# Turning a unit's exponentials three entries behind its scores, and weighing one step later, in the last attention of an audio tower

## The chip, the cores and the metric

The kernel runs on one core of a Trainium2 chip, as one program in one launch. The metric is the device time of the program in microseconds (us); lower is better. The engines are TensorE (PE, with PEld for its weight loads), VectorE (DVE), ScalarE (ACT), GpSimd (POOL) and SyncE (SP), which issues the DMAs. Each engine works through its own queue in order, and the engines wait for each other on semaphores.

## The reference

Four batches of 750 frames of 128 features go through a tower of four layers, each an attention and a feed-forward part. Convolving with a context of 3 leaves T = 748 tokens. The change lies in the last attention, which has 8 heads of 128:

```python
q = proj(Wq) / scale
kk_ = proj(Wk) / scale
v = proj(Wv)
dot = jnp.einsum('bhtd,bhsd->bhts', q, kk_)
causal = jnp.tril(jnp.ones((t, t), dtype=bool))
dot = jnp.where(causal[None, None], dot, -jnp.inf)
attn = jax.nn.softmax(dot, axis=-1)
out = jnp.einsum('bhts,bhsd->bhtd', attn, v)
out = out.transpose(0, 2, 1, 3).reshape(b, t, h * k)
return out @ Wo.T
```

Ahead of it, in the third layer, stands an additive attention, with a tanh for every pair of a query and a key; behind it the last feed-forward part.

## The kernel before

The program has a front part, a long run over experts (up to about 3,100 us), and a tail. The tail does the third and fourth layer for the four batches in four kinds of part: part 0 is the additive attention and a pooling with gates, part 1 the third layer's feed-forward, part 2 the last attention, part 3 the last feed-forward. Batch b uses lane b % 2 of buffers. `tail_order` writes the order out: part 2 of batch b - 1 is woven with part 0 of batch b, then part 3 of b - 1 with part 1 of b; the last batch's parts 2 and 3 stand alone. `woven` places each step at the middle of its share of its part's cost, by hand-given costs (`last_attention_cost` for the last attention), and sorts. Every engine walks the same list `TAIL`, and does its own share of each step.

**The last attention.** Its list `LAST` has 64 entries: for each head e six scores, one for each tile u of 128 query tokens (a unit), and among them the next head's "query" and "value", which form the head's query and its values:

```python
for u in (5, 3, 4, 0):
    out.append(("score", e, u))
if e + 1 < E:
    out.append(("query", e + 1, None))
out.append(("score", e, 1))
if e + 1 < E:
    out.append(("value", e + 1, None))
out.append(("score", e, 2))
```

So head e has the entries 8e + 2 (unit 5) to 8e + 9 (unit 2): units 5, 3, 4, 0, the query, unit 1, the values, unit 2. Unit u has u + 1 tiles of keys, 128(u + 1) of them and 748 at most. Step i does a share of three entries at once:

- PE first weighs unit i - 3 (L1543): for each tile of keys, turned exponentials times values, summed in the heads' bank. It waits for DVE's copy of the first three turned tiles (semaphore `taken0`) and, for a unit of more than three, for ACT's copy of the others (`taken1`). Then it turns the first three tiles of unit i - 2 (L1557, `spread(0)`), after the wait for that unit's exponentials (`slot_done`). Then it forms entry i: scores (L1579 and the mask, L1584), query (L1568) or values (L1572), after a wait for the entry i - 2 to have left the same score slot; entries take two slots in turns. Last it turns the other tiles of unit i - 2 (`spread(1)`), into the same one bank, after DVE's copy of the first three.
- DVE adds the weighed heads of unit i - 3, divided by the sum, to the hidden state (L2546, L2549), copies the first turned tiles of unit i - 2 out (L2555), and takes the maximum of the scores of entry i and its negative (L2563, L2565).
- ACT copies the other turned tiles of unit i - 2 out (L1953), then takes the exponentials of entry i with their sum (L1964), or copies the query (L1971) or the values (L1973) out.

A lane has two buffers of exponentials (`probs`) and one of turned ones (`probsT`).

**The additive attention beside it.** For each of its tiles of queries u there are four quarters, steps `("add", u, q)`. In each ACT takes four tanh of 128x748 (L1914), in quarter 1 of u > 0 with the softmax exponentials of the tile before among them (L1898). PE sums the tanh into the scores (L1419) in quarters 0, 2 and 3, with products (L1408) and turning (L1428) in quarter 2, and turning and weighing (L1433) in quarter 3; in quarter 1 of u > 0 it does nothing. DVE takes a maximum in quarter 0 (L2460), and copies turned tiles in quarters 2 and 3. After the last tile follow a pooling (steps `("pool", 0)` to 2) and its gate (`("gate", 0)` and 1), small work of DVE in the main.

Of the kernel before, what the change touches and what calls it, by code (L numbers as in the profile page):

```python
# [29 lines left out]
P = 128  # L30
# [4 lines left out]
E = 8  # L35
# [364 lines left out]

def slot_of(entry):
    return Y_SLOT if entry[0] == "score" and causal_keys(entry[2]) <= 512 else X_SLOT


def last_entry(i):
    return LAST[i] if 0 <= i < len(LAST) else (None, None, None)
# [7 lines left out]
def last_attention_cost(i):  # L414
    tiles = [last_entry(i - lag)[2] for lag in (0, 2, 3)]
    fill, spread, weigh = (0 if u is None else u + 1 for u in tiles)
    more = {"query": 1.4, "value": 1.2}.get(last_entry(i)[0], 0.2)
    return more + 0.22 * fill + 0.16 * spread + 0.25 * weigh
# [6 lines left out]
def tail_steps(b, part):  # L425
# [18 lines left out]
    if part == 2:  # L444
        return [(("last", i), last_attention_cost(i)) for i in range(len(LAST) + 3)]
# [71 lines left out]
def audio_tower(nc, A, per_turn):  # L517

    with ExitStack() as ctx:
# [138 lines left out]
        def flat(ap):  # L658
            return ap[:, :, :].rearrange("p t d -> p (t d)")
# [62 lines left out]
        HEADS_BANK, SPREAD_BANK = 3, 4  # L722

# [248 lines left out]
        def _(pe):  # L972
# [393 lines left out]
            def tail():  # L1366
# [154 lines left out]
                def last(lane, k, i):  # L1521
# [7 lines left out]
                    def slot_done(entry):  # L1529

                        pe.wait_ge(S[f"slot_done_{k}"], base["slot", k] + entry + 1)

                    what, e, u = last_entry(i - 3)
                    if what == "score":
                        tiles = u + 1
                        if LAST_UNIT[i - 3]:
                            pe.wait_ge(S[f"heads_done_{k}"], n.take(f"heads_done_{k}"))
                        slot_done(LAST_AT["value", e, None])
                        taken(k)
                        if tiles > 3:  # L1540
                            pe.wait_ge(S[f"taken1_{k}"], n.take(f"taken1_{k}"))
                        for j in range(tiles):
                            mm = pe.matmul(ps[:, HEADS_BANK, 0:D], lane.probsT[:, j, :], lane.V[e % 2][:, j, :],  # L1543
                                           start=(j == 0), stop=(j == tiles - 1))
                        mm.then_inc(S[f"heads_ready_{k}"], 1)

                    def spread(half):
                        what, e, u = last_entry(i - 2)
                        if what != "score" or u < 3 * half:
                            return  # L1550
                        if half == 0:
                            slot_done(i - 2)
                        else:

                            pe.wait_ge(S[f"taken0_{k}"], n.now(f"taken0_{k}") + 1)
                        for j in range(3 * half, min(3 * half + 3, u + 1)):
                            mm = pe.transpose(ps[:, SPREAD_BANK, (j % 3) * P:(j % 3 + 1) * P],  # L1557
                                              lane.probs[LAST_UNIT[i - 2] % 2][:, j * P:(j + 1) * P], ident)
                        mm.then_inc(S[f"spread{half}_{k}"], 1)

                    spread(0)
# [27 lines left out]
                    spread(1)  # L1589
                    if i == len(LAST) + 2:  # L1590
                        n.take(f"heads_done_{k}")
# [68 lines left out]
        def _(act):  # L1660
# [212 lines left out]
            def tail():  # L1873
# [75 lines left out]
                def last(lane, k, i):  # L1949
                    what, e, u = last_entry(i - 2)  # L1950
                    if what == "score" and u >= 3:
                        act.wait_ge(S[f"spread1_{k}"], n.take(f"spread1_{k}"))
                        act.activation(flat(lane.probsT[:, 3:u + 1, :]), ps[:, SPREAD_BANK, 0:(u - 2) * P], ACT.Copy)\  # L1953
                            .then_inc(S[f"taken1_{k}"], 1)
# [5 lines left out]
                    if what == "score":  # L1960
                        unit, keys = LAST_UNIT[i], causal_keys(u)
                        at = unit % 2
                        act.wait_ge(S[f"max_ready_{k}"], n.take(f"max_ready_{k}"))
                        act.activation(cut(lane.probs[at][:, 0:keys], keys), slot_ap(entry, keys), ACT.Exp,  # L1964
                                       bias=lane.neg_top[:, at:at + 1], scale=float(D) ** -0.5,
                                       accum_out=lane.total[:, unit % 4:unit % 4 + 1]).then_inc(S[f"slot_done_{k}"], 1)
                        return
# [48 lines left out]
        def _(v):  # L2016
# [383 lines left out]
            def tail():  # L2400
# [140 lines left out]
                def last(lane, k, i):  # L2541
                    what, e, u = last_entry(i - 3)
                    if what == "score":
                        unit = LAST_UNIT[i - 3]
# [6 lines left out]
                    what, e, u = last_entry(i - 2)  # L2551
                    if what == "score":
                        tiles = min(3, u + 1)
                        v.wait_ge(S[f"spread0_{k}"], n.take(f"spread0_{k}"))
                        v.tensor_copy(flat(lane.probsT[:, 0:tiles, :]), ps[:, SPREAD_BANK, 0:tiles * P])\  # L2555
                            .then_inc(S[f"taken0_{k}"], 1)
# [10 lines left out]
                    if i == len(LAST) + 2:  # L2567
                        v.drain()
# [166 lines left out]
```

## Time and profile before

| what | value |
|---|---|
| time, median of 3 runs | 4616.09 us (4615.9 to 4616.59) |
| time of the profiled execution | 4617.71 us |
| its span, first to last instruction | 4615.9 us |
| mean granted clock of TensorE | 0.946 |
| PE busy | 4177.5 us (91%) |
| DVE busy | 2783.5 us (60%) |
| ACT busy | 2903.9 us (63%) |
| POOL busy | 693.1 us (15%) |

The span is that of the profiled execution, which has a time of its own. Busy times of PE are of pipelined instructions whose ends are modelled, so one that does not wait begins before the one ahead of it has ended. In the rows below, a number in brackets is the time for which the engine sat idle before the instruction, with the engine, the tile and the line that ended it.

### The profile page before, as it was taken

What the parts mean: (1) busy time and instruction counts of PE and PEld (TensorE: products, weight loads), DVE (VectorE), ACT (ScalarE), POOL (GpSimd) and SP (SyncE); (2) the same over time, 40 slices, a digit from 0 to 9 for tenths busy, and PEclk for the clock granted to TensorE, in tenths of its full rate; (3) what the DMA queues carried; (4) which work ended last, traced back from release to release, by engine and by line L of the source; (5) the groups of instructions that cost most, each with busy time, mean ns of one, the idle gap of its engine ahead of it and who ended that gap; (6) DMA issues with size and microseconds to landing.
All of it is one profiled execution on the core that took longest, in us unless ns stands there. A gap on an engine that the chain in (4) does not pass through costs nothing.

```text
span 4615.9 us, 66988 instructions
## 1 busy us (share of the span) xinstructions
PE 4177.5 (91%) x24723; PEld 2308.0 (50%) x24723; DVE 2783.5 (60%) x6451; ACT 2903.9 (63%) x6181; POOL 693.1 (15%) x466
## 2 busy tenths in 40 slices
PE   6788679999999999999999999868889888988988
PEld 4455434444444444444444444335556555555565
DVE  5655567777777777777777777522452344344244
ACT  1222247777777787777777777674665574474533
POOL 0000112222222222222222222100000000000000
PEclk9868779999999999999999999989999999999999
DMA  2000043324242424334242424000000000000000
GB/s 108 1 28 0 23 47 48 51 41 63 38 65 39 53 45 50 59 43 57 39 60 49 53 39 51 24 31 28 32 1 23 21 1 14 27 1 5 23 4 4
DMA packets 94421, 160.48 MB, mean 35 GB/s; under 512 B 18272, under 2 KB 75024, under 8 KB 93712
## 3 DMA queue, kind: packets, MB, share of 16 engines
q1 hardware_dynamic: 94096, 156.20, 20.3%
q8 instruction: 198, 3.24, 0.3%
q14 instruction: 127, 1.04, 0.1%
HBM read 74.04 MB, written 7.82 MB: 18 GB/s over the span
## 4 chain that ended last, share of the span: by engine, by line
PE 76%; DVE 9%; ACT 6%; issue 6%; DVEq 2%; POOL 1%; DMA 1%; POOLq 0%; PEld 0%; PEldq 0%; SPq 0%; ACTq 0%
PE ps L1131 12%; PE ps L1167 12%; PE ps L1487 11%; PE ps L1141 10%; PE ps L1201 4%; PE ps L1210 3%; PE ps L1122 2%; PE ps L1543 2%; PE ps L1018 2%; PE ps L1419 2%; PE ps L1579 2%; DVE peaks L2180 2%; PE ps L1230 2%; PE ps L1003 1%; PE ps L1031 1%
## 5 line engine op out<-in xcount | busy, mean ns | idle before, releaser
L2180 DVE TENSOR_REDUCE peaks<-ps 128x1 f32<-128x748 f32 (+1 forms) x1536 | 1408.9, 934 | 480.8 <-PE ps L1141 458.4
L1750 ACT ACTIVATE masked<-ps 128x384 f32<-128x384 f32 (+3 forms) x1536 | 683.5, 486 | 193.8 <-PE ps L1131 181.6
L1750 ACT ACTIVATE probs<-ps 128x384 f32<-128x384 f32 (+1 forms) x1536 | 663.2, 484 | 73.8 <-PE ps L1131 73.4
L892 POOL TENSOR_TENSOR rstd<-var,minus_half 128x6 f32<-128x6 f32 x104 | 138.3, 1329 | 2899.9 <-DVE var L2413 1510.2
L1131 PE MATMUL ps<-shared 98*128 98x384 bf16 (+3 forms) x1536 | 447.2, 327 | 4.4 <-ACT probs L1750 1.7
L1131 PE MATMUL ps<-q_stack,k_stack 98*128 98x384 bf16 (+3 forms) x1536 | 449.7, 328 | 1.0
L1141 PE MATMUL ps<-k_stack,q_stack 96*128 96x374 bf16 (+1 forms) x1536 | 380.5, 329 | 36.1 <-DMA k_stack<-parts 21.9
L1141 PE MATMUL ps<-shared 96*128 96x374 bf16 (+1 forms) x1536 | 372.2, 323 | 7.4 <-DVE peaks L2180 6.5
L1131 PEld LDWEIGHTS ps<-shared 98*128 98x128 bf16 (+1 forms) x1536 | 148.0, 103 | 336.4 <-ACT masked L1750 125.9
L1131 PEld LDWEIGHTS ps<-q_stack,k_stack 98*128 98x128 bf16 (+1 forms) x1536 | 149.6, 103 | 328.4 <-ACT masked L1750 121.2
L1141 PEld LDWEIGHTS ps<-k_stack,q_stack 96*128 96x128 bf16 (+1 forms) x1536 | 154.6, 105 | 158.5 <-DVE peaks L2180 43.1
L1141 PEld LDWEIGHTS ps<-shared 96*128 96x128 bf16 (+1 forms) x1536 | 155.7, 104 | 116.6 <-issue 38.5
L1201 PE MATMUL ps<-attT,wr 128*128 128x364 f32 (+1 forms) x512 | 208.4, 491 | 2.7
L1878 ACT ACTIVATE hid<-ps,wts 128x384 f32<-128x384 f32 (+1 forms) x256 | 146.3, 573 | 63.7 <-PE ps L1487 52.4
L1210 PE MATMUL ps<-hid,wr 128*128 128x364 f32 (+1 forms) x512 | 171.1, 477 | 0.0
L1487 PE MATMUL ps<-hid,wts 128*128 128x364 f32 (+1 forms) x512 | 169.5, 478 | 0.0
L1791 ACT ACTIVATE hid<-ps,wr 128x384 f32<-128x384 f32 (+1 forms) x256 | 139.9, 572 | 44.0 <-PE ps L1201 40.7
L1167 PE MATMUL ps<-masked,shared 128*32 128x384 f32 (+3 forms) x1536 | 160.5, 490 | 0.6 <-ACT masked L1750 0.6
L1167 PE MATMUL ps<-probs,V 128*32 128x384 f32 (+1 forms) x1536 | 160.5, 490 | 0.0
L1167 PE MATMUL ps<-masked,V 128*32 128x384 f32 (+3 forms) x1536 | 160.5, 490 | 0.0
L1167 PE MATMUL ps<-probs,shared 128*32 128x384 f32 (+1 forms) x1536 | 160.5, 490 | 0.0
L1487 PEld LDWEIGHTS ps<-hid,wts 128*128 128x128 f32 x512 | 96.8, 190 | 62.1
(550 smaller groups left out, 7670.8 us busy)
## 6 DMA issues: line engine op xcount, KB each, us to landing
shared<-parts SPq DMA_DIRECT2D x192, 187.0 KB, 9.2
wr<-in_l SPq DMA_DIRECT2D x32, 580.5 KB, 3.6
q_stack<-parts SPq DMA_DIRECT2D x96, 187.0 KB, 8.0
k_stack<-parts SPq DMA_DIRECT2D x96, 187.0 KB, 10.0
wts<-in_l SPq DMA_DIRECT2D x32, 514.5 KB, 3.5
wrow<-in_l_rows SPq DMA_DIRECT2D x32, 320.0 KB, 4.2
wq<-in_l SPq DMA_DIRECT2D x32, 192.0 KB, 3.4
const<-in_const SPq DMA_DIRECT2D x1, 4202.5 KB, 12.3
```

The costliest lines, as they stand in the source:

```text
L892: pool.tensor_tensor(lane.rstd, lane.var, minus_half[:, :], ALU.pow).then_inc(S["rstd_ready"], 1)
L1018: mm = pe.matmul(ps[:, 4 + t % 4, 0:width], lhs, rhs, start=(i == 0), stop=(i == len(terms) - 1))
L1131: pe.matmul(out[0:m, 0:hi - lo], k_stack[k][0:STACK + SHIFT, head, j * P:j * P + m], q_stack[k][0:STACK + SHIFT, head, lo:hi], start=True, ...
L1141: mm = pe.matmul(out[0:m, a, 0:T // 2], q_stack[k][0:STACK, head, j * P:j * P + m], k_stack[k][0:STACK, head, a * T // 2:(a + 1) * T // 2] ...
L1167: mm = pe.matmul(ps[at:at + PLACE, 6, 0:hi - lo], V32[x % 2][0:m, j, head, :], probs_ring(SIDE * b + i)[0:m, 0:hi - lo], start=(j == 0), s ...
L1201: pe.matmul(out[:, 0:hi - lo], wr[:, WR_UP + f * P:WR_UP + (f + 1) * P], attT[:, lo:hi], start=True, stop=True).then_inc(S["ring_ready"], 1)
L1210: mm = pe.matmul(out[:, 0:hi - lo], wr[:, WR_DOWN + f * P:WR_DOWN + (f + 1) * P], hid[:, f, lo:hi], start=(f == 0), stop=(f == FT - 1))
L1487: mm = pe.matmul(ps[:, bank, 0:hi - lo], w, rhs[:, lo:hi], start=(c == 0), stop=(c == len(terms) - 1))
L1750: act.activation(probs_ring(u)[0:m, 0:hi - lo], src[0:m, 0:hi - lo], ACT.Exp, scale=float(HD) ** -0.5).then_inc(S["ring_done"], 1)
L1791: act.activation(dst[:, lo:hi], src[:, 0:hi - lo], ACT.Gelu, bias=wr[:, bias:bias + 1])\
L1878: act.activation(dst, src, func, **more).then_inc(S[f"feat_done_{k}"], 1)
L2180: v.tensor_reduce(peaks[0:m, g, j, head:head + 1], src[0:m, :, 0:T // 2], XY, ALU.max)\
```

## The change

Two lags get names: a unit's exponentials are turned three entries behind its scores (before: two), and weighed four behind (before: three). The second half of a unit's turning is issued in front of the step's scores, no longer behind them. A third buffer of exponentials and a second of turned ones, in room of the weights' tensor that is free then, serve both lanes. DVE copies the first turned tiles before it adds the weighed heads. The attention has 68 steps in place of 67, and the costs by which the two parts are woven go by the new lags.

```diff
+SPREAD_LAG, WEIGH_LAG = 3, 4
...
 def last_attention_cost(i):
-    tiles = [last_entry(i - lag)[2] for lag in (0, 2, 3)]
+    tiles = [last_entry(i - lag)[2] for lag in (0, SPREAD_LAG, WEIGH_LAG)]
...
-        return [(("last", i), last_attention_cost(i)) for i in range(len(LAST) + 3)]
+        return [(("last", i), last_attention_cost(i)) for i in range(len(LAST) + WEIGH_LAG)]
...
+        SPARE = E * W4_END + P - E * W4_END % P
+        more_probsT = tokens(shared[:, SPARE:SPARE + TP])
+        more_probs = shared[:, SPARE + TP:SPARE + 2 * TP]
+
+        def last_probs(lane, i):
+            return (*lane.probs, more_probs)[LAST_UNIT[i] % 3]
+
+        def last_probsT(lane, i):
+            return (lane.probsT, more_probsT)[LAST_UNIT[i] % 2]
...
-                    what, e, u = last_entry(i - 3)
+                    at = i - SPREAD_LAG
+                    turned_tiles = last_entry(at)[2] + 1 if last_entry(at)[0] == "score" else 0
+
+                    def spread(half):
+                        for j in range(3 * half, min(3 * half + 3, turned_tiles)):
+                            mm = pe.transpose(ps[:, SPREAD_BANK, (j % 3) * P:(j % 3 + 1) * P],
+                                              last_probs(lane, at)[:, j * P:(j + 1) * P], ident)
+                        mm.then_inc(S[f"spread{half}_{k}"], 1)
+
+
+                    what, e, u = last_entry(i - WEIGH_LAG)
+                    if what == "score" and u < 3:
+                        taken(k)
+                    elif what == "score":
+                        pe.wait_ge(S[f"taken1_{k}"], n.take(f"taken1_{k}"))
+                    if turned_tiles:
+                        slot_done(at)
+                        spread(0)
                     if what == "score":
                         tiles = u + 1
-                        if LAST_UNIT[i - 3]:
+                        if LAST_UNIT[i - WEIGH_LAG]:
                             pe.wait_ge(S[f"heads_done_{k}"], n.take(f"heads_done_{k}"))
                         slot_done(LAST_AT["value", e, None])
+                        for j in range(tiles):
+                            mm = pe.matmul(ps[:, HEADS_BANK, 0:D], last_probsT(lane, i - WEIGH_LAG)[:, j, :],
+                                           lane.V[e % 2][:, j, :], start=(j == 0), stop=(j == tiles - 1))
+                        mm.then_inc(S[f"heads_ready_{k}"], 1)
+                    if turned_tiles > 3:
+
                         taken(k)
-                        if tiles > 3:
-                            pe.wait_ge(S[f"taken1_{k}"], n.take(f"taken1_{k}"))
-                        for j in range(tiles):
...
-                    spread(0)
+                        spread(1)
                     what, e, u = entry = last_entry(i)
...
                     if what is not None:
                         mm.then_inc(S[f"slot_ready_{k}"], 1)
                         n.take(f"slot_done_{k}")
-                    spread(1)
...
                 def last(lane, k, i):
-                    what, e, u = last_entry(i - 2)
+                    what, e, u = last_entry(i - SPREAD_LAG)
                     if what == "score" and u >= 3:
                         act.wait_ge(S[f"spread1_{k}"], n.take(f"spread1_{k}"))
...
                 def last(lane, k, i):
-                    what, e, u = last_entry(i - 3)
+                    what, e, u = last_entry(i - SPREAD_LAG)
                     if what == "score":
-                        unit = LAST_UNIT[i - 3]
+                        tiles = min(3, u + 1)
+                        v.wait_ge(S[f"spread0_{k}"], n.take(f"spread0_{k}"))
+                        v.tensor_copy(flat(last_probsT(lane, i - SPREAD_LAG)[:, 0:tiles, :]),
+                                      ps[:, SPREAD_BANK, 0:tiles * P]).then_inc(S[f"taken0_{k}"], 1)
+                    what, e, u = last_entry(i - WEIGH_LAG)
+                    if what == "score":
+                        unit = LAST_UNIT[i - WEIGH_LAG]
                         rtotal = lane.rtotal[:, unit % 2:unit % 2 + 1]
                         v.reciprocal(rtotal, lane.total[:, unit % 4:unit % 4 + 1])
                         v.drain()
```

## Rows read from the trace of the kernel before

**Rows 1.** Stretches of the last attention: length, busy time (instructions) of each engine.

```profile
core 0: us, PE busy (x) PEld busy (x) DVE busy (x) ACT busy (x) POOL busy (x), PEclk, DMA share, GB/s
3245.00:3481.00 236.00, 197.74 (x1359) 134.65 (x1359) 112.35 (x353) 142.07 (x265) 2.08 (x2) 0.96 0.03 11
...
4009.00:4246.00 237.00, 199.46 (x1357) 135.94 (x1358) 112.19 (x353) 141.78 (x265) 1.73 (x2) 0.95 0.02 5
4391.00:4550.00 159.00, 131.10 (x805) 98.25 (x804) 78.76 (x246) 55.50 (x144) 0.00 (x0) 0.97 0.00 1
```

**Rows 2.** Waits of PE in the lone stretch (4391 to 4550): total, times, longest.

```profile
PE ps L1543 <- ACT parts L1953: 13.6, 24, 0.7
PE ps L1543 <- DVE parts L2555: 5.8, 9, 1.2
PE ps L1557 <- DVE parts L2555: 3.1, 9, 0.4
```

**Rows 3.** One head of the lone stretch in order of time: start, duration, engine.

```profile
4434.82 1.43 PE L1579 MATMUL ps<-k_stack,q_stack 128*128 128x374 f32 x4
...
4436.08 0.21 PE L1584 MATMUL ps<-maskb,identb 128*128 128x108 bf16 x1
...
4438.11 0.91 PE L1543 MATMUL ps<-y,parts 128*128 128x128 f32 x6 [0.56 <-DVE parts L2555]
4438.32 0.19 ACT L1964 ACTIVATION_READ_ACCUMULATOR parts<-ps,wrow 128x1 f32 x1
...
4438.85 0.49 PE L1557 MATMUL ps<-const,parts 128*128 128x128 f32 x3
...
4439.18 1.24 PE L1579 MATMUL ps<-k_stack,q_stack 128*128 128x320 f32 x4
4439.38 0.56 DVE L2555 COPY parts<-ps 128x384 f32<-128x384 f32 x1
...
4440.26 0.22 PE L1584 MATMUL ps<-maskb,identb 128*128 128x128 bf16 x1
...
4440.32 0.50 PE L1557 MATMUL ps<-const,parts 128*128 128x128 f32 x3
4440.52 0.82 DVE L2563 TENSOR_REDUCE wrow<-ps 128x1 f32<-128x640 f32 x1 [0.58 <-PE ps L1584]
4440.85 0.49 ACT L1953 ACTIVATE parts<-ps 128x384 f32<-128x384 f32 x1 [1.24 <-PE ps L1557]
...
4441.48 1.58 PE L1543 MATMUL ps<-q_stack,parts 128*128 128x128 f32 x12 [0.67 <-ACT parts L1953]
4441.49 0.15 DVE L2546 RECIPROCAL wrow<-wrow 128x1 f32<-128x1 f32 x1
...
4453.56 1.42 PE L1579 MATMUL ps<-k_stack,q_stack 128*128 128x374 f32 x4
```

**Rows 4.** Waits of PE in the third woven stretch (4009 to 4246).

```profile
PE ps L1543 <- ACT probsT L1953: 8.2, 11, 1.8
PE ps L1557 <- DVE probsT L2555: 6.7, 9, 3.3
PE ps L1543 <- DVE probsT L2555: 5.4, 3, 3.8
PE ps L1557 <- ACT probs L1964: 4.8, 3, 2.7
PE ps L1579 <- ACT x L1973: 2.7, 1, 2.7
PE ps L1428 <- ACT parts L1898: 2.4, 1, 2.4
```

**Rows 5.** The same woven stretch in order of time, around a copy of values.

```profile
4092.65 1.72 ACT L1914 ACTIVATE hid<-q_stack,wr 128x748 f32<-128x748 f32 x2
...
4095.12 1.72 ACT L1914 ACTIVATE hid<-q_stack,wr 128x748 f32<-128x748 f32 x2
...
4096.74 0.80 ACT L1973 ACTIVATE x<-ps 128x768 f32<-128x768 f32 x1
...
4097.59 1.52 PE L1579 MATMUL ps<-xnT,QT 128*128 128x374 f32 x4 [2.69 <-ACT x L1973]
```

More of the change, by code:

```diff
@@ L1537, in last @@
                             pe.wait_ge(S[f"heads_done_{k}"], n.take(f"heads_done_{k}"))
                         slot_done(LAST_AT["value", e, None])
-                        taken(k)
-                        if tiles > 3:
-                            pe.wait_ge(S[f"taken1_{k}"], n.take(f"taken1_{k}"))
-                        for j in range(tiles):
-                            mm = pe.matmul(ps[:, HEADS_BANK, 0:D], lane.probsT[:, j, :], lane.V[e % 2][:, j, :],
-                                           start=(j == 0), stop=(j == tiles - 1))
@@ L1545, in last @@
-                        mm.then_inc(S[f"heads_ready_{k}"], 1)
-                    def spread(half):
-                        what, e, u = last_entry(i - 2)
[L1549 to L1559, printed above, removed]
@@ L1588, in last @@
                         n.take(f"slot_done_{k}")
-                    spread(1)
-                    if i == len(LAST) + 2:
+                    if i == len(LAST) + WEIGH_LAG - 1:
                         n.take(f"heads_done_{k}")
@@ L1949, in last @@
                 def last(lane, k, i):
-                    what, e, u = last_entry(i - 2)
+                    what, e, u = last_entry(i - SPREAD_LAG)
                     if what == "score" and u >= 3:
                         act.wait_ge(S[f"spread1_{k}"], n.take(f"spread1_{k}"))
-                        act.activation(flat(lane.probsT[:, 3:u + 1, :]), ps[:, SPREAD_BANK, 0:(u - 2) * P], ACT.Copy)\
+                        act.activation(flat(last_probsT(lane, i - SPREAD_LAG)[:, 3:u + 1, :]), ps[:, SPREAD_BANK, 0:(u - 2) * P], ACT.Copy)\
                             .then_inc(S[f"taken1_{k}"], 1)
@@ L1963, in last @@
                         act.wait_ge(S[f"max_ready_{k}"], n.take(f"max_ready_{k}"))
-                        act.activation(cut(lane.probs[at][:, 0:keys], keys), slot_ap(entry, keys), ACT.Exp,
+                        act.activation(cut(last_probs(lane, i)[:, 0:keys], keys), slot_ap(entry, keys), ACT.Exp,
                                        bias=lane.neg_top[:, at:at + 1], scale=float(D) ** -0.5,
@@ L2550, in last @@
                                                ALU.mult, ALU.add).then_inc(S[f"heads_done_{k}"], 1)
[L2551 to L2556, printed above, removed]
                     what, e, u = entry = last_entry(i)
@@ L2566, in last @@
                                         ALU.mult).then_inc(S[f"max_ready_{k}"], 1)
-                    if i == len(LAST) + 2:
+                    if i == len(LAST) + WEIGH_LAG - 1:
                         v.drain()
```

## The prediction

> **What bounds the kernel now.** I read the page's engine table first: TensorE (PE) is the busiest engine. Then I cut the tail of the program into stretches. The last attention runs four times, once for each batch. Three times it is woven with the next batch's additive attention, and the fourth time it runs alone. The first and the third woven stretch and the lone one are in [rows 1]. The reader is to see that PE idles about 38 us of each woven stretch (236 - 197.7 and 237 - 199.5) and 28 us of the lone one (159 - 131.1), and that DVE and ACT are busy between a third and two thirds of the time. So no engine is full. What a change of order can win is PE's waits, at most 3 x 38 + 28 = 142 us of 4616, and the next view says which waits these are.
>
> In the lone stretch [rows 2] they are three: the weighing (L1543) waits for ACT's copy of the second half of the turned exponentials or for DVE's copy of the first half, and the second half's transposes (L1557) wait for DVE's copy of the first. That is 13.6 + 5.8 + 3.1 = 22.5 us in 42 waits. An instruction that does not wait starts 0.16 before the modelled end of the one ahead (4440.32 against 4440.26 + 0.22 in [rows 3]), so each wait is 0.16 longer than its row: 22.5 + 42 x 0.16 = 29.2 us, or 3.65 per head. One head takes 4453.56 - 4434.82 = 18.74 us [rows 3], so some 15.1 of it is work.
>
> In a woven stretch [rows 4] the same three waits are 8.2, 6.7 and 5.4. Beside them stand waits for exponentials (4.8), for a copy of the values (2.7) and for the additive attention's exponentials (2.4). Together 30.2 of the 37.5 us.
>
> **Part by part: what stays.** The same transposes, matmuls, copies, maxima and exponentials are issued. One step is added at each attention's end, with one weighing that used to stand in the step before. The new buffers are on-chip room that is already there: no DMA, no new instruction. This costs nothing as long as PE has the work of other steps beside it, and if not, one weighing of three tiles, 4438.85 - 4438.11 = 0.74 us [rows 3].
>
> **What is removed.** The weighing used to follow the second half's transposes directly, so it waited for a whole ACT copy (0.49, 4440.85 [rows 3]) and the hand-over. Now a unit's second half is turned ahead of a score and weighed after it, so the copy lies beside a score of 0.3 to 1.3 us. The wait for the first half's copy ahead of a short weighing goes as well, since a whole score stands between. Nearly all of 13.6 + 5.8 goes.
>
> **What is added.** I walked one lone head in the new order, with PE's start-to-start times of [rows 3]: three turned tiles 0.33, a weighing 0.74 for three tiles and 1.42 for six (1.58 - 0.16; so 0.23 per tile), the score of unit 4 (640 keys) 1.14, and by its columns an estimate of 0.9 for unit 3 and 0.3 for unit 0. Four waits come out of it.
> (a) Unit 4's score needs its two banks free, that is unit 5's exponentials: done at 4438.51 (4438.32 + 0.19) against a score that ended at 4436.29 (4436.08 + 0.21), 2.22 later, plus 0.14 of hand-over. Between them PE now has 0.5 (weighing unit 1) + 0.9 (score 3) + 0.33 (turning unit 2), started 0.16 early: 1.6. Wait 0.75. Before, the same exponentials were covered by a wait that is now gone.
> (b) Unit 5's second half now follows its first half with only a weighing of three tiles between. DVE takes the first half after unit 4's maximum: 1.01 from the score's end (4440.48) to DVE's next start (4441.49), then a copy of 0.56 and 0.06. PE's cover is 0.33 + 0.74 - 0.16. Wait 0.72. For units 3 and 4 the weighing between is of six and of four tiles, which covers the copy.
> (c) Every step now begins with the wait for ACT's copy of the last unit's second half, because the transposes share one bank. Behind unit 5 stands only unit 0's score: 0.49 + 0.03 + 0.49 + 0.11 against 0.33 + 0.3. Wait 0.5.
> (d) The same behind unit 4, two tiles, unit 1's score as cover: 0.2, an estimate.
> Together 2.15 per head in place of 3.65: 1.5 won, 12 us over eight heads. The bounds of the lone stretch are 8 (two of the small covers fail) and 16 (the last head, which has no query and no values behind it, wins more, and (c) and (d) vanish).
>
> A rule speaks against (b). The Trainium skill, Perfetto Trace Analysis, section Optimizing Tensor Performance (Matmuls), has independent groups rotate through different banks so that one's evacuation runs beside the next one's matmuls; here both halves stay in one bank and move closer together. By that rule every second half waits out its copy, and the sum is that of the third rival below; by the rows two of three are covered by the weighing.
>
> **The woven stretches.** The queue that matters is ACT's. A quarter of the additive attention puts four tanh on it, 3.24 us (two in 1.62, as 4095.12 to 4096.74 [rows 5]), and with the additive exponentials 4.09 (4092.65 to 4096.74). What is queued behind waits: here the values' copy, and PE lost 2.69 for it. The change moves ACT's copy of a second half to one entry later, and makes PE wait for it at the start of the following step, ahead of all that step's work. The cost function also puts some quarters one entry later. I worked out both orders from it: ten quarters per stretch stand directly ahead of an entry that has such a copy, before (entries 12, 13, 20, 21, 29, 30, 36, 37, 45, 46) and after (13, 14, 22, 23, 29, 31, 38, 39, 45, 47). The price of each new place is ACT's lateness less PE's own work. Ahead of a unit 0: exponentials of unit 4 (2.0 after its score, from (a) scaled) + 3.24 + 0.49 + 0.11, less 1.7 of PE: 4.1. Ahead of a query: 4.7 - 3.1 = 1.6. Ahead of a unit 1: 4.6 - 2.0 = 2.6, and 3.7 where the quarter is a second one, with its exponentials. The additive attention's own PE work covers part: 199.5 - 131.1 = 68.4 us over 28 quarters [rows 1] is 2.4 each, but a second quarter has none on PE. So entry 29 costs 1.7, 45 costs 1.7, 39 (a second quarter ahead of it) 3.7, 47 1.3, and 23 and 31 0.2 each; 13, 14, 22 and 38 are covered. Sum 8.8.
> The rest of the new waits: (b) where no quarter stands between units 4 and 0, four heads, 2.9; (c) in two heads, 1; (a) in the first head, 1. At the stretch's end the DVE's own chains stay: the pooling holds a first half's copy (3.3 now, 1.8 as the pooling moves one entry back), 0.9 before it, the gate holds the last copy (3.8 now, 3.3), 0.8 beside it. The additive attention's last exponentials get a step of cover (2.4 now, 0.8). Sum 21.5 in place of 30.2: 8.7 won, 26 in three stretches. What goes is the values' copy and the exponentials that were caught behind a quarter, because those quarters now stand one entry later. Bounds per stretch: 0 (every cover is off by one quarter) and 15 (the ten places cost half, (b) is hidden).
>
> **Sum.** 12 + 26 = 38 off the profiled execution's span of 4615.9, whose own time was 4617.7; the median is 4616.1, and I take the sum from that: 4578.
>
> **The rivals.**
> First: the woven stretches give nothing, since ten copies still stand behind ten quarters; only the lone stretch wins. For it: the count is ten both times. Against: the waits of 2.7 and 2.4 stand at quarters that move. 4616 - 12 = 4604.
> Second: PE gets ahead, and in the woven stretches only the DVE chains at the end stay, 7.6. For it: ACT is idle for 95 of 237 us there [rows 1]. 30.2 - 7.6 = 22.6, three times, and 12: 4536.
> Third: every second half waits for its copy, 0.56 + 0.2, in all 24 of a stretch. Lone: three such and (a), (c), (d) are 3.7 per head, so nothing is won. Woven: 18.2 in place of 2.9, so 6.6 lost each: 4616 + 20 = 4636. Against: the weighings of 1.42 and 0.96 between.
> Fourth, the other side as well: PE at a step's start waits out each quarter whole, because the score behind it is what ACT waits for next, and neither engine's work covers the other's. Its place is the ten entries; its price 3.24 each, 32.4 in place of 8.8, so 14.9 lost per stretch: 4616 + 45 - 12 = 4649. It decides once a place costs 2.2 on average (8.7 and a third of 12 used up). For it: the 2.69 of [rows 5]. Against: the old order had ten such places and only 8.2 of wait at them. The Trainium skill, Perfetto Trace Analysis, section Tensor Engine Instruction, says that ACT and DVE are strict first-in, first-out, which makes such a copy wait out its quarter; the trace agrees, with the values' copy starting at the tanh's end.
>
> **Chances and range.** 0.62 for the forecast (its own range 4562 to 4600), 0.18 for the first rival, 0.08 for the second, 0.06 each for the third and fourth. The range is 4555 (16 + 3 x 15) to 4608 (8 and nothing): the second, third and fourth lie outside, 0.20. 0.2% of 4616 is 9.2 us, about what a measurement of this kernel can tell from no change. Faster by more: the forecast, the second and most of the first, 0.81. Within: 0.11. Slower: 0.08.
>
> **What would show it.** Right: the head's period in the lone stretch near 17.2, waits of L1543 on ACT's copy nearly gone there, new waits of about 0.75 on L1579 for exponentials and on L1557 for DVE's copy, and a wait of 3 to 4 us in each woven stretch at the turning of entry 36. Wrong: L1557 waiting for ACT's copy for more than 22 us in a woven stretch, a lone period above 18.2, or PE's idle time there not below 28.

## The result and the profile after

The changed kernel takes 4598.41 us (median, 4596.27 to 4599.35) against 4616.34 for the kernel before on the same chip: 0.9959 of it, 95% interval 0.9947 to 0.997. That is 18 us faster where 38 were forecast. The time lies inside the range (4555 to 4608); the forecast's own range (4562 to 4600) just holds it. But the 38 were 12 of the lone stretch and 26 of the woven ones, and what came is of another make: 15 and 3. That is the picture of the first rival, in which the woven stretches give nothing.

The profiled execution took 4599.35 us with a span of 4597.6. Lines have moved in the changed kernel: the weighing is L1572 (was L1543), the turning L1553 (L1557), the scores L1596 (L1579), the query L1585, the values L1589, ACT's exponentials L1980 (L1964), ACT's copy of a second half L1969 (L1953), of the values L1989 (L1973), DVE's copy of a first half L2562 (L2555). In the additive attention the products are L1423 (L1408), the sums L1434 (L1419), the turning L1443 (L1428), ACT's softmax exponentials L1914 (L1898) and its tanh L1930 (L1914).

A stretch is taken here from the first matmul of values to DVE's last addition of heads. This view gives its length, then busy time and instructions of PE, PEld, DVE, ACT and POOL, then PE's granted clock:

```profile
3247.50:3481.40 233.90, 197.91 (x1355) 136.43 (x1356) 110.52 (x346) 141.78 (x262) 1.32 (x1) 0.95 0.02 9
3629.00:3860.20 231.20, 195.41 (x1355) 134.01 (x1356) 110.55 (x346) 141.66 (x262) 1.32 (x1) 0.96 0.02 7
4007.90:4242.30 234.40, 198.61 (x1355) 136.61 (x1356) 110.52 (x346) 141.66 (x262) 1.32 (x1) 0.94 0.02 5
4390.10:4530.80 140.70, 126.74 (x804) 97.27 (x804) 76.98 (x239) 56.32 (x142) 0.00 (x0) 0.97 0.00 1
```

Cut in the same way, the kernel before has 232.9, 234.6, 234.6 and 156.0 (its stretches of [rows 1] are cut 2 to 3 us wider). So the lone stretch lost 15.3 and the woven ones changed by +1.0, -3.4 and -0.2. Together that is 17.9, the whole gain. The reader should also see the second and the third row: 1355 matmuls each, and PE idle for 35.8 us in both (231.2 - 195.4 and 234.4 - 198.6), yet 3.2 us apart. The difference is busy time at a granted clock of 0.96 and of 0.94. Single stretches can so differ by some 3 us with the same waits in them, so the comparisons below go by means of three, with PE's idle time beside them.

PE's waits in the lone stretch of the changed kernel, beside [rows 2] (total, times, longest):

```profile
PE ps L1553 <- DVE parts L2562: 5.5, 8, 1.3
PE ps L1596 <- ACT parts L1980: 4.4, 8, 0.8
PE ps L1553 <- ACT parts L1969: 2.4, 8, 0.3
```

Three waits per head stand where some five stood (42 in eight heads), and they are the new ones (b), (a) and (c) of the prediction, in this order. The weighing waits no more. One head in order of time (start, duration), beside [rows 3]:

```profile
4429.08 1.44 PE L1596 MATMUL ps<-k_stack,q_stack 128*128 128x374 f32 x4
...
4432.83 1.34 PE L1596 MATMUL ps<-k_stack,q_stack 128*128 128x320 f32 x4 [0.51 <-ACT parts L1980]
...
4435.84 0.55 PE L1553 MATMUL ps<-const,parts 128*128 128x128 f32 x3 [0.61 <-DVE parts L2562]
...
4436.97 0.55 PE L1553 MATMUL ps<-const,parts 128*128 128x128 f32 x3 [0.30 <-ACT parts L1969]
4437.35 1.50 PE L1572 MATMUL ps<-q_stack,parts 128*128 128x128 f32 x12
...
4445.92 1.44 PE L1596 MATMUL ps<-k_stack,q_stack 128*128 128x374 f32 x4
```

The period is 4445.92 - 4429.08 = 16.84 us, against 18.74 before. The six-tile weighing (the 1.50 row) now starts right behind the turning.

PE's waits in the third woven stretch, beside [rows 4]:

```profile
PE ps L1553 <- DVE shared L2562: 6.0, 4, 3.2
PE ps L1553 <- ACT probsT L1969: 5.4, 4, 3.4
PE ps L1572 <- DVE shared L2562: 4.8, 2, 4.1
PE ps L1553 <- DVE probsT L2562: 4.1, 8, 1.1
PE ps L1423 <- ACT parts L1914: 3.5, 3, 1.5
PE ps L1443 <- ACT parts L1914: 2.0, 1, 2.0
PE ps L1434 <- ACT merged L1930: 1.9, 1, 1.9
PE ps L1596 <- ACT x L1989: 1.9, 1, 1.9
...
PE ps L1596 <- ACT probs L1980: 0.9, 1, 0.9
```

Before, the six named waits were 30.2. These nine are 30.5, and PE's whole idle time in the stretch is 35.8 in place of 36.6 (234.6 - 198.0). Mostly the names have changed: the weighing's waits for copies (8.2 and 5.4) are gone but for the 4.8 at the end, and waits of the turning and of the additive attention's own operations (L1423, L1443, L1434) stand in their place.

### The profile page after: what moved, and what is told of

It reads as the page before. It is cut to its first block, busy times and chain, and to the rows that moved or that the text cites. A ratio compares the mean times of both kernels' runs of the same rounds, so it can differ in the third digit from the quotient of the medians.

```text
span 4597.6 us, 67024 instructions
## 1 busy us (share of the span) xinstructions
PE 4172.1 (91%) x24723; PEld 2309.2 (50%) x24723; DVE 2782.4 (61%) x6451; ACT 2906.2 (63%) x6181; POOL 692.8 (15%) x466
## 3 DMA queue, kind: packets, MB, share of 16 engines
q8 instruction: 198, 3.24, 0.3%
## 4 chain that ended last, share of the span: by engine, by line
PE 74%; DVE 9%; issue 6%; ACT 5%; DVEq 2%; PEld 1%; POOL 1%; DMA 1%; PEldq 0%; POOLq 0%; SPq 0%; ACTq 0%
PE ps L1146 12%; PE ps L1182 12%; PE ps L1502 11%; PE ps L1156 10%; PE ps L1216 4%; PE ps L1225 4%; PE ps L1137 2%; PE ps L1033 2%; PE ps L1434 2%; PE ps L1245 2%; DVE peaks L2196 2%; PE ps L1596 1%; PE ps L1572 1%; PE ps L1018 1%; PE ps L1046 1%
```

## The experiments

Each was timed over several rounds beside the kernel before on the same chip; the ratio is to that. The two stretches are told apart by the start-to-start period of the three weavings (which holds the feed-forward part behind each too), with PE's idle time in it, and by the length of the lone stretch. Periods, idle times and lone stretches are of one profiled execution each. "The lags" stand below for all that the change does to the engines' shares: the lags, the second half ahead of the scores and DVE's copy ahead of the adding; these three were not tried apart.

| kernel | median us | ratio, interval | mean woven period | PE idle in it | lone |
|---|---|---|---|---|---|
| before | 4616.34 | 1 | 382.0 | 44.6 | 156.0 |
| after | 4598.41 | 0.9959 (0.9947 to 0.997) | 380.9 | 43.5 | 140.7 |
| e1_old_weave | 4624.21 | 1.0013 (1.0004 to 1.0021) | 388.7 | 47.1 | 140.6 |
| e2_new_weave | 4601.23 | 0.9966 (0.9953 to 0.9978) | 377.2 | 40.0 | 156.7 |
| e9_lone_only | 4584.52 | 0.9926 (0.9913 to 0.994) | 377.2 | 40.0 | 140.7 |
| e8_dve_copies | 4588.59 | 0.9934 (0.992 to 0.9949) | 375.0 | 39.7 | 142.3 |
| e10_lone_two_banks | 4580.54 | 0.992 (0.9906 to 0.9934) | 377.3 | 40.0 | 135.5 |
| e12_both_best | 4583.72 | 0.993 (0.9916 to 0.9943) | 377.3 | 39.6 | 135.5 |

**The two halves of the change in the woven stretches.** The change does two things there: it puts turning and weighing one entry later, and, through the cost function, it puts some quarters of the additive attention at other entries. The first pair of runs does one without the other.

e1_old_weave, the new lags with the quarters at their old entries (the 68th step is put in behind the 67th):

```diff
-    tiles = [last_entry(i - lag)[2] for lag in (0, SPREAD_LAG, WEIGH_LAG)]
+    tiles = [last_entry(i - lag)[2] for lag in (0, 2, 3)]
...
-        return [(("last", i), last_attention_cost(i)) for i in range(len(LAST) + WEIGH_LAG)]
+        return [(("last", i), last_attention_cost(i)) for i in range(len(LAST) + 3)]
...
+        if step == ("last", len(LAST) + 2):
+            out.append((b, part, ("last", len(LAST) + 3)))
...
```

> The changed kernel with every additive quarter at the entry where the kernel before had it; the lags of three and four stay. Theory A (the win of the woven stretches is lost because PE, once it no longer waits for the last attention's copies, meets the additive attention's tanh and exponentials on ACT): the order matters little, 4598 within 6, woven stretches of 233 to 237 us. Theory B (the quarters that moved by one entry cost what the lags gain): without the move the forecast 8 us per stretch appear, 4575 to 4582.

e2_new_weave, the old lags with the quarters at the changed kernel's entries (its empty 68th step left out):

```diff
-    tiles = [last_entry(i - lag)[2] for lag in (0, 2, 3)]
+    tiles = [last_entry(i - lag)[2] for lag in (0, 3, 4)]
...
-        return [(("last", i), last_attention_cost(i)) for i in range(len(LAST) + 3)]
+        return [(("last", i), last_attention_cost(i)) for i in range(len(LAST) + 4)]
...
-    return order + woven((B - 1, 2)) + woven((B - 1, 3))
+    order += woven((B - 1, 2)) + woven((B - 1, 3))
+    return [entry for entry in order if entry[2] != ("last", len(LAST) + 3)]
```

> The kernel before, lags of two and three, with the additive quarters at the entries of the changed kernel. Theory A: 4616 within 6. Theory B: the move alone costs about 8 us in each of three woven stretches, 4635 to 4642.

Both runs fell outside both theories: 4624.21 is above what either gave for the first, and 4601.23 below what either gave for the second. But the four corners are now there. With the old lags a woven period is 382.0 at the old places and 377.2 at the new ones. With the new lags it is 388.7 and 380.9. So the new places win 4.8 to 7.8 per period, and the lags lose 6.7 at the old places and 3.7 at the new ones. The lone stretch depends on the lags alone: 140.6 and 140.7 with the new ones, 156.0 and 156.7 with the old. In the woven stretches, then, what the prediction took for one gain is a gain and a loss of nearly the same size.

In PE's idle time alone the new places win 4.6 with the old lags and 3.6 with the new ones, and the lags lose 2.5 at the old places and 3.5 at the new ones, so there the two hardly depend on each other. The other 4.2 of the 6.7 are busy time: 341.6 per period against 337.4 for the same matmuls (within one of 1832). The third woven stretch of e1_old_weave, and the same stretch before:

```profile
4026.40:4267.20 240.80, 202.26 (x1355) 140.50 (x1356) 110.85 (x347) 141.37 (x262) 1.32 (x1) 0.93 0.02 5
4009.90:4244.50 234.60, 197.96 (x1355) 135.21 (x1356) 110.78 (x347) 140.66 (x262) 1.32 (x1) 0.95 0.02 5
```

The granted clock is 0.93 in all three of its stretches, against 0.96, 0.95 and 0.95. What brings the lower clock was not tried.

PE's waits in the third woven stretch show where the idle time is. e1_old_weave:

```profile
PE ps L1559 <- DVE probsT L2568: 14.2, 10, 4.9
PE ps L1559 <- ACT probsT L1975: 9.5, 5, 3.4
PE ps L1449 <- ACT parts L1920: 3.0, 1, 3.0
```

e2_new_weave (its turning is L1558, its weighing L1544):

```profile
PE ps L1558 <- DVE probsT L2556: 7.6, 11, 3.4
PE ps L1544 <- ACT probsT L1954: 6.3, 11, 0.7
PE ps L1544 <- DVE probsT L2556: 4.3, 3, 2.8
PE ps L1409 <- ACT parts L1899: 3.1, 4, 1.2
```

With the new lags it is the turning (L1559 in the first) that waits, 23.7 us in 15 waits, for a DVE or an ACT that is behind. With the old lags at the new places the weighing's eleven waits for ACT's copy are short, 0.7 at most, where the longest of [rows 4] was 1.8. And 3.1 us at the products (L1409) are there with the old lags too: that wait comes with the places. Beside it this stretch has 1.6 at the turning and 0.7 at the sums of the additive attention.

**The lags in the lone stretch alone.** e9_lone_only keeps the shares of before for the woven batches (as `last_before`) and the new ones for the last batch, at the new places, on all three engines:

```diff
...
-                        last(lane, k, *at)
+                        (last if b == B - 1 else last_before)(lane, k, *at)
...
```

> The lags of three and four in the last batch's attention alone; the three woven ones have the lags of before, at the quarters' places of the changed kernel. Theory C: the two winnings add, 17 from the places and 15 from the lone stretch, 4584 to 4588, under both kernels. Theory D or a coupling of the stretches: no better than the changed kernel, 4597 or more.

It takes 4584.52, in the expected interval, 14 us less than the changed kernel. So the lags in the woven stretches cost nearly what they win in the lone one: the same sign as in the corners, in the whole time, where the intervals of the two kernels stand apart.

**The weaving taken away.** In both kernels the last attention and the next batch's additive attention were put one behind the other (e5_unwoven_after, e6_unwoven_before):

```diff
-        order += woven((b - 1, 2), (b, 0)) + woven((b - 1, 3), (b, 1))
+        order += woven((b - 1, 2)) + woven((b, 0)) + woven((b - 1, 3), (b, 1))
```

> The changed kernel with the first three last attentions not woven: each stands ahead of the next batch's additive attention, as the fourth stands alone in any case. Theory C (where the last attention runs alone the lags win 15 us; woven, the additive attention's work on PE already covers more than half of the old waits, and the new waits stand behind the queues of ACT and DVE): this kernel is about 61 us (4 x 15.3) under the kernel before with the same edit, whatever both lose by not being woven. Theory D (the lags win only in the last batch, by something particular to it, its lane or its buffers): 15 to 20 us.

> The kernel before with the first three last attentions not woven: the other side of that pair. Both theories: each lone attention takes 156 us as the fourth does, and the kernel is far above 4616, since PE then has only the additive attention's work for the time of its tanh. Theory C: about 61 us above the changed kernel with the same edit; theory D: 15 to 20.

4704.42 (ratio 1.0186, 1.0172 to 1.02) and 4767.77 (1.0322, 1.0308 to 1.0336): the change is worth 63.4 us there, 15.8 for each of four lone attentions. Each of them wins as the one lone stretch did: they are 140.9 to 141.4 long with the change and 156.0 to 157.1 without. What takes the gain away in the woven ones is the work beside them.

**Half the tanh.** Is it the length of the tanh on ACT's queue? Both kernels were run with each tanh over 374 of 748 columns, which leaves out half of the tanh and keeps every place and wait (e3_half_tanh_after, e4_half_tanh_before):

```diff
-        last = act.activation(tanh_buffers[4 * (s % TANH_SLOTS) + i][:, 0:T], lane.QT[1][:, 0:T], ACT.Tanh,
+        last = act.activation(tanh_buffers[4 * (s % TANH_SLOTS) + i][:, 0:T // 2], lane.QT[1][:, 0:T // 2], ACT.Tanh,
```

> The changed kernel with each tanh of the additive attention over 374 columns in place of 748, so half of the tanh is left out: a quarter on ACT is some 1.9 us in place of 3.24. Theory A: with ACT's queue short the lags win in the woven stretches as they do in the lone one, so this kernel is 40 to 55 us under the kernel before with the same cut. Theory B and a bound by PE: the two cut kernels differ by 18 us as the whole ones do.

> The kernel before with each tanh over 374 columns in place of 748, half of the tanh left out. It is the other side of the run with the changed kernel. Theory A: some 10 us off each woven stretch, near 4585, and the changed kernel with the same cut 40 to 55 us under it. Theory B: the difference stays 18.

4561.49 (0.9878, 0.9865 to 0.9892) and 4587.18 (0.9934, 0.992 to 0.9947): 25.7 us apart, where 18 and 40 to 55 had been set against each other. The third woven stretch of e3_half_tanh_after:

```profile
PE ps L1553 <- DVE shared L2562: 6.1, 4, 3.2
PE ps L1572 <- DVE shared L2562: 4.8, 2, 4.1
PE ps L1553 <- DVE probsT L2562: 4.1, 8, 1.1
PE ps L1553 <- ACT probsT L1969: 3.0, 4, 2.1
```

The same stretch of e4_half_tanh_before has this wait for ACT's copies, at the weighing:

```profile
PE ps L1543 <- ACT probsT L1953: 5.8, 11, 0.7
```

The wait for ACT's copy fell from 5.4 to 3.0, so the tanh are part of it. But without the change it fell by as much, from 8.2 to 5.8, and the waits for DVE's copies, 15.0 in all, did not move. In PE's idle time the change wins 1.4 per woven period here (37.76 to 36.34), where it wins 1.1 with the whole tanh (44.56 to 43.46). So the theory that ACT's queue swallows the whole gain falls. The two cut kernels are some 8 us further apart than the whole ones, mostly in PE's busy time (337.0 to 335.3 per period); how much of that hangs on ACT's queue is not shown.

**DVE in place of ACT for the second halves.** e8_dve_copies takes the copy at issue off the queue with the tanh on it, in all four attentions:

```diff
-                        act.wait_ge(S[f"spread1_{k}"], n.take(f"spread1_{k}"))
-                        act.activation(flat(last_probsT(lane, i - SPREAD_LAG)[:, 3:u + 1, :]), ps[:, SPREAD_BANK, 0:(u - 2) * P], ACT.Copy)\
-                            .then_inc(S[f"taken1_{k}"], 1)
...
+                    what, e, u = last_entry(i - SPREAD_LAG)
+                    if what == "score" and u >= 3:
+                        v.wait_ge(S[f"spread1_{k}"], n.take(f"spread1_{k}"))
+                        v.tensor_copy(flat(last_probsT(lane, i - SPREAD_LAG)[:, 3:u + 1, :]),
+                                      ps[:, SPREAD_BANK, 0:(u - 2) * P]).then_inc(S[f"taken1_{k}"], 1)
```

> The changed kernel with DVE, no longer ACT, copying a unit's second half out, behind its adding of the weighed heads. Theory E: the waits on ACT's copies vanish from the woven stretches and come back only in part on DVE, 4586 to 4594. Theory F: DVE then is later with maxima and first halves, in the lone stretch too, so 4600 or more.

4588.59, some 10 us less than the changed kernel (0.9934 and 0.9959, each against the kernel before on its chip; the intervals just touch). Its woven stretches are 227.0, 227.1 and 227.3 long, and the third one's waits are:

```profile
PE ps L1553 <- DVE shared L2557: 6.4, 5, 3.3
PE ps L1572 <- DVE shared L2557: 5.4, 2, 4.4
PE ps L1553 <- DVE probsT L2557: 4.5, 8, 1.1
...
PE ps L1553 <- DVE probsT L2571: 1.1, 3, 0.4
```

The 5.4 for ACT's copy has become 1.1 for DVE's (L2571); the waits for the first halves rise from 14.9 to 16.3, and the rest stands nearly as it was. DVE could take it: it is busy for 119 us of 227 with the copies on it. In the lone stretch, where no tanh stands in the way, the same edit costs 1.6 (142.3 against 140.7). That ACT's copy at a step's start is a real price of the new order in the woven stretches is shown by this run: 3.8 us of PE's idle time per period (43.5 to 39.7). The other 2 of the 5.9 by which the period fell are busy time (337.4 to 335.3), and with the same woven shares e12_both_best, below, has the idle time again (39.6) but not the shorter busy time.

**A second bank.** In the lone stretch of e10_lone_two_banks (otherwise e9_lone_only) the second half is turned into a bank of its own, so that neither half waits for the other's copy:

```diff
-                            mm = pe.transpose(ps[:, SPREAD_BANK, (j % 3) * P:(j % 3 + 1) * P],
+                            mm = pe.transpose(ps[:, (SPREAD_BANK, SECOND_BANK)[half], (j % 3) * P:(j % 3 + 1) * P],
...
-                    if what == "score" and u < 3:
-                        taken(k)
-                    elif what == "score":
-                        pe.wait_ge(S[f"taken1_{k}"], n.take(f"taken1_{k}"))
+                    if what == "score":
+                        taken(k)
...
```

The wait for ACT's copy of the second half then stands directly ahead of the weighing.

> As the run with the lags in the lone attention only, and there the second half of a unit is turned into a bank of its own, so its transposes wait no longer for DVE's copy of the first half, nor the next unit's for ACT's copy of the second. If the one bank sets the new waits of the lone stretch (5.5 on DVE's copies, 2.4 on ACT's), most of these go: 6 to 10 us less than that run, 4576 to 4580. If DVE's place behind the maximum or ACT's queue sets them, within 3 us of it.

The lone stretch falls from 140.7 to 135.5, and the whole time by 4.0 (4584.52 to 4580.54, within the intervals of both): short of the 6 to 10 that were expected if the one bank set these waits. Its waits:

```profile
PE ps L1595 <- ACT parts L2051: 4.1, 8, 0.5
PE ps L1573 <- ACT parts L2040: 2.3, 8, 0.3
...
PE ps L1554 <- DVE parts L2661: 0.7, 1, 0.7
```

The wait (b) for DVE's copy goes from 5.5 in eight to 0.7 in one, so (b) was the shared bank. The Trainium skill, Perfetto Trace Analysis, section Optimizing Tensor Performance (Matmuls), has independent groups rotate through different banks so that the copy of one runs beside the matmuls of the next; here the trace agrees. That rule had been weighed against the change with a price on every second half; in the lone stretch the rows show the wait only at unit 5's. The wait for ACT's copy has only changed place, from the turning to the weighing (L1573): 2.4 and 2.3.

**ACT's quarters one entry later.** In e7_tanh_later, ACT alone takes each quarter behind the entry that followed it, so that its copies come first; e11_best_tanh_later does the same to e10_lone_two_banks:

```diff
+                turns = list(TAIL)
+                for j in range(len(turns) - 2, -1, -1):
+                    if turns[j][2][0] == "add" and turns[j][2][1] < NT and turns[j + 1][2][0] == "last":
+                        turns[j:j + 2] = turns[j + 1], turns[j]
```

> The changed kernel, with ACT doing each tanh quarter behind the last-attention entry that follows it, no longer ahead of it; PE and DVE keep their order. Theory E (in the woven stretches PE's new wait at a step's start is for an ACT copy that stands behind a quarter): the 5.6 us per stretch of waits of the turning transposes on ACT go, and the kernel is 8 to 15 us under the changed one, 4584 to 4590. Theory F (DVE's copies in front of the score, and the chains of pooling and gate, are what is left): within 5 us of 4598, or worse, since tanh and exponentials come later for PE's sums.

> The kernel with the lags and two banks in the lone attention and the lags of before in the woven ones, with ACT's tanh quarters behind the entry that follows them. Theory E: old waits on ACT's copies (6.3 us per stretch) and for exponentials go as well, 4565 to 4575. Theory F: within 5 us of 4580, or above.

4801.27 (1.0401, 1.0383 to 1.0418) and 4788.19 (1.0371, 1.0355 to 1.0386): 203 and 208 us lost against the same kernels without the delay. The waits around the second woven stretch of e7_tanh_later (3680 to 3980):

```profile
PE ps L1434 <- ACT attT L1930: 14.6, 4, 4.2
PE ps L1423 <- ACT probs L1914: 11.5, 4, 4.0
PE ps L1434 <- ACT hid L1930: 11.1, 5, 2.9
PE ps L1434 <- ACT merged L1930: 8.9, 3, 4.3
```

PE's order had not been changed, and its sums (L1434) and products (L1423) now wait for the tanh and for the exponentials in 16 waits of 2.9 on average. The waits for ACT's copies, which were to go, are still 4.3 there (5.6 in the second stretch of the changed kernel). There is no slack on this side: what the copies win by going first, the additive attention loses at once and more.

**The best pieces together.** e12_both_best is the changed kernel with e8_dve_copies' share of DVE in the woven batches and e10_lone_two_banks' shares in the last:

```diff
-                        last(lane, k, *at)
+                        (last if b == B - 1 else last_woven)(lane, k, *at)
```

> The two best pieces together: in the woven stretches the changed kernel with DVE copying the second halves too, and in the lone stretch the changed kernel with the second half in a bank of its own, copied by ACT. If the two stretches are independent, the changed kernel's 4598 loses 2.3, 5.9 and 4.8 in the woven periods (as measured with DVE's copies alone) and 5.2 in the lone one (140.7 to 135.5): about 4580, within 5; the woven stretches near 227 each and the lone one near 135.5. The rival: what DVE's copies won was won in the stretch behind them (the last feed-forward with the next batch's), and what two banks won needs the old order in the woven stretches; then above 4587.

4583.72, within the 5 of the expected 4580, with a lone stretch of 135.5. Its woven stretches are 228.5, 229.2 and 230.7 instead of 227 each; PE's idle time in them is that of e8_dve_copies (31.7, 32.0 and 32.2 against 31.9, 32.2 and 32.3), and the difference lies in busy time at a granted clock of 0.96, 0.95 and 0.94 against 0.96 in all three. By its interval it can't be told from e10_lone_two_banks (0.993 against 0.992), which keeps the old lags in the woven stretches. Both beat the changed kernel and the one before.

## Why the prediction was wrong in size

**The lone stretch: right.** Forecast 12 us (bounds 8 to 16), measured 15.3. The weighing's waits are gone, as it said. With the 0.16 added to a row as the prediction did, (b) is 0.77 (forecast 0.72), (a) 0.67 (0.75) and (c) 0.46 (0.5). (d), 0.2, is not there. These waits are 1.90 per head in place of 2.15, and the period is 16.84 where near 17.2 was named. What is won per head, 18.74 - 16.84, is by chance 1.90 too; over eight heads that is 15.2.

**The woven stretches: the step that failed** is "Sum 21.5 in place of 30.2: 8.7 won, 26 in three stretches". Measured in the third stretch is 30.5 in place of 30.2, and the period fell by 1.1 on average. (The terms of that sum add up to 21.3, and in the list of the ten old places entry 13 should be 14; neither changes the forecast by more than 1 us.) By the terms of that sum, with the rows of the third stretch:

| term | forecast | measured |
|---|---|---|
| ACT's copies at a step's start, the ten places and (c) | 9.8 | 5.4 |
| DVE's copies: (b), the pooling, the gate | 9.7 | 14.9 |
| exponentials (a) | 1 | 0.9 |
| the additive attention's own waits for ACT | 0.8 | 7.4 |
| the values' copy | 0 | 1.9 |

The ten places were on the whole priced too high. The largest of them was right. The copy of entry 36's second half stands behind a second quarter on ACT, and PE's wait for it was forecast at 3.7; it comes at the turning of the next unit. From the second woven stretch, in order of time, first ACT and then PE:

```profile
3761.39 0.91 ACT L1930 ACTIVATE merged<-QT,hqb 128x748 f32<-128x748 f32 x1
3762.20 0.38 ACT L1969 ACTIVATE parts<-ps 128x256 f32<-128x256 f32 x1
```

```profile
3762.63 0.36 PE L1553 MATMUL ps<-const,parts 128*128 128x128 f32 x1 [3.37 <-ACT parts L1969]
3785.79 0.55 PE L1553 MATMUL ps<-const,parts 128*128 128x128 f32 x3 [1.35 <-ACT parts L1969]
3792.47 1.52 PE L1423 MATMUL ps<-xnT,QT 128*128 128x374 f32 x4 [1.49 <-ACT probs L1914]
```

The second PE row is the place at entry 45, forecast at 1.7. The third is what became of the place at entry 47, forecast at 1.3: the copy itself is covered, but the additive attention's products, which were to cover it, wait 1.49 for their own exponentials.

Two terms were mis-sized. First, the additive attention's own waits, 7.4 instead of 0.8. The walk went through the last attention's waits and took the additive attention's PE work as cover that is always ready. But its products, turning and sums wait for the same ACT, and they do so at the new places with the old lags too (3.1, 1.6 and 0.7 in e2_new_weave). Second, DVE's copies, 14.9 instead of 9.7. Around the pooling and the gate they are 10.8 instead of 6.8: one wait of 3.2 (forecast 1.8), one of 4.1 (3.3), and one of 1.5 that the walk did not have. Elsewhere they are 4.1 instead of 2.9: (b) in six heads instead of four, and two waits of 0.4 at unit 4's second half, which had been counted as covered.

Behind the two sizes lies a sign. The prediction spoke of the lags as the gain of the woven stretches, less ten priced places. The corners show that the lags lose there (3.7 to 6.7 per period, 3.5 and 2.5 of it PE's idle time), and that what is won (4.8 to 7.8) comes with the quarters' places, a by-product of the cost function. Its sentence that "what goes is the values' copy and the exponentials that were caught behind a quarter, because those quarters now stand one entry later" named that source, though the values' copy kept a wait of 1.9 of its 2.7. It did not see that the lags would be a loss there, with the moved places or without.

**The rivals.** The first was the nearest: 4604 against 4598. Its reason, as many copies behind quarters as before, was not the one: four waits of 5.4 are left of ten places, and other waits took the rest. The second (4536) is out, as PE did not get ahead. The third gives no gain in the lone stretch, and is out by the 15.3. The fourth is out by its price of 3.24 for each place; four waits, two of them behind a quarter, 5.4 in all, are far below the 2.2 per place from which it decides. Its mechanism is there at the copy of entry 36, where the wait is 3.37, about the 3.24 of a quarter's four tanh. The Trainium skill, Perfetto Trace Analysis, section Tensor Engine Instruction, has ACT and DVE as strict first-in, first-out queues; the trace agrees in the rows above, where the copy follows the quarter's last tanh directly. In e7_tanh_later the order on the queue is turned round, and the tanh's side pays.

**What stays open.** The third stretch's trace shows DVE's copy for the wait of 3.2 starting (4226.19) right behind the pooling's operations, and the one for the wait of 4.1 (4239.52) right behind the gate's; that another order there would cover them was not tried. Nor was it tried which of the lags, the second half's place and DVE's order loses in the woven stretches, and why the granted clock is lower with the new lags at the old places.

## What to carry to other kernels

A wait taken off one engine is won only where nothing else paces that engine: the same change won 15 us in each lone attention and 1 us per period beside a second stream, so price the other stream's waits for the same queues too, not just its work as cover. When a change moves an order through a cost function, the moved order is a change of its own: run it without the rest, and the rest without it. The lowest time here came from the moved places, with the lags only where the attention runs alone, and the second half there in its own bank: 4580.5 instead of 4598.4. e9_lone_only and e12_both_best lie within its interval.

## What the runs showed of the hardware

Two stretches with the same instructions and the same idle time of PE (35.8 us) differed by 3.2 us in length, with granted clocks of 0.96 and 0.94; e12_both_best against e8_dve_copies shows the same, up to 3.4. So a time can move by some microseconds with no wait changed, and PE's idle time is to be read beside it. In the second woven stretch of the changed kernel the weighing of unit 4 right behind the wait of 3.37 took 2.34 us, and that of the next head 1.28; the granted clock is 0.97 and 0.94 from 3744.6 to 3783.1, and 1.00 in the 96 us ahead. There a wait cost more than its own length. And one entry's delay of ACT's tanh, with nothing added and no other engine's order changed, cost 203 us over three weavings, 68 each, where the delay was meant to let copies of about half a microsecond go first.
